# Linear-attention mix of a graph layer: its k side moved from the head stage into the steps of the message stage

## The chip, the cores and the metric

The kernel runs on one core of a Trainium2 chip. The metric is the device time of one execution in microseconds (us); less is better. A core has five engines, which run their own instruction streams and meet at semaphores: PE (TensorE, matmuls), DVE (VectorE), ACT (ScalarE), POOL (GpSimd) and SP (SyncE, which here only issues DMAs), and 16 DMA engines that share the transfers of all queues. The SBUF is the on-chip memory of 128 partitions, PSUM the banks into which PE writes.

## What is computed

2500 nodes of 512 features and 80 000 edges pass through one layer: the input is normalized to xn, and an attention over the edges (GNN) and a linear attention over the nodes (mix) are both added to x; a mixture of experts follows, which the change doesn't touch.

```python
xn = _layernorm(x)
x = x + gnn(xn, src, dst) + mix(xn)
# gnn, 8 heads of 64
h_e = jnp.einsum('nf,hfd->hnd', xn, W_e)
h_r = jnp.einsum('nf,hfd->hnd', xn, W_r)
alpha = leaky_relu(score(h_r, src, dst), 0.2)
ex = jnp.exp(alpha.T - m[src])
denom = jax.ops.segment_sum(ex, src, num_segments=N)[src]
msg = (ex / (denom + 1e-16))[:, :, None] * transpose(h_e[:, dst], (1, 0, 2))
gnn = jax.ops.segment_sum(msg, src, num_segments=N)
# mix, 8 heads, slices of 32
q = softmax(x_mid @ Wq, axis=-1)      # x_mid = xn @ W_in + b_in, by heads
k = softmax(x_mid @ Wk, axis=-2)      # over the nodes
kv = jnp.einsum('bhns,bhnc->bhsc', k, x_mid @ Wv)
mix = jnp.einsum('bhns,bhsc->bhnc', q, kv) @ W_out + b_out
```

## The kernel before, in words

All is float32. Nodes are handled in NB = 20 tiles of L = 125, edges sorted by source in 336 groups of two tiles of 128. The functions run one after the other; a function starts on all engines when every engine, SP's waits among them, has ended the one before.

- **sort_and_project** (L110) is the head. A loop over the 20 node tiles projects xn to the row of h_r (`row_v`, with 8 columns of score terms: 520 floats), to h_e (`row_e`, 512 floats), and to q and k of the mix, while the edges are sorted between the tiles. SP stores `target_rows`, `message_rows` and `source_parts` (h_r once more, as three bfloat16 parts, 381 KB a tile) in DRAM, L271 to L277, then the sort's results and `local_ids`, and loads W_out (L279 to L281). Behind the loop stands the **mix tail**: ACT takes the exp of all k (`kt_all`), PE turns each k tile (L787), DVE normalizes x once more to `xn` (L498), PE sums k times xn over the tiles (L799), then come the division by k's sums, Wv (L811), W_out, and for each tile q times the result (L827), which DVE adds to `x_sb` (L625). k's softmax runs over all nodes, so its sum is not there before the last tile. During the tail SP loads the `source_parts` back into SBUF (L288).
- **score_edges** (L978) goes through the 336 groups: POOL gathers two tiles of `target_rows` (2080 bytes a row, L1082), PE, DVE and ACT make the scores.
- **softmax_weights** (L1204) makes the weights ex of all edges and zeroes the sums.
- **gather_messages** (L1322), the message stage, goes through the 336 groups again. `in_turns` sets the order of each engine's steps by hand: a step's first number is how many groups it runs behind. POOL gathers two tiles of `message_rows` (2048 bytes a row, L1364) into one of six buffers; DVE makes a one-hot matrix of the local source node (L1381) and multiplies the rows by the weights (L1385, which ACT has laid into PSUM, L1424); PE adds the messages by node into `ps_sum` (L1409) and, from the same one-hot, the weights into `ps_den` (L1410); DVE adds both to the sums of the group's node tile two groups later (L1395, L1397):

```python
v.tensor_tensor(messages[h][:, :, :].rearrange("p j (h d) -> p (j h) d", d=D),
                rows[q % RING][:, :, :].rearrange("p j (h d) -> p (j h) d", d=D),
                of_group.unsqueeze(2).broadcast_to([P, PAIR, D]), ALU.mult).then_inc(messages_set, 1)
in_turns(TURNS, ((0, weigh), (2, add_up)), TURN)
nc.tensor.matmul(ps_sum[h][:, :], onehot[h][:, j, :], messages[h][:, j, :], start=j == 0, stop=j == GROUP - 1)
```

- **route_and_share** (L1429) divides the sums by the denominators, adds them to x and goes on to the experts.

## Time and profile before

| | |
|---|---|
| median of 3 runs (lowest to highest) | 2792.01 us (2790.37 to 2794.05) |
| the profiled execution: its own time, span, mean TensorE clock | 2791.45 us, 2789.6 us, 0.949 |
| busy, share of the span: PE, DVE, ACT, POOL | 87%, 79%, 25%, 53% |
| head stage with the mix tail, from the start to | 500.7 us |
| score stage | 500.7 to 1480.6 us |
| softmax of the weights | 1480.6 to 1623.5 us |
| message stage | 1623.5 to 2474.8 us |
| routing and experts | 2474.8 to 2789.6 us |

The shares are averages over stages that have different bounds; each stage is read for itself. Times in the views count from the span's start. The clock is the part of TensorE's full clock that was granted: 1.00 is 2.4 GHz, 0.50 is 1.2 GHz.

### The profile page before, as it was taken

How to read it: one execution, taken by the hardware profiler on the slowest of the kernel's cores; microseconds unless marked ns; L12 is line 12 of the kernel's file. 1: busy time of each engine (PE TensorE's matmuls, PEld its weight loads, DVE VectorE, ACT ScalarE, POOL GpSimd, SP SyncE). 2: the span in 40 equal slices, each digit the busy share in tenths (PEclk: the TensorE clock that was granted, in tenths of full speed). 3: DMA queues.
4: the chain of work that ended last, by engine and by line, in shares of the span. 5: the costliest groups of instructions: out<-in, count | busy, mean ns of one | idle time of the engine just before them, and what ended most of it. 6: DMA issues, size and time to landing. Idle time of an engine off the chain costs nothing. (4 is left out here: it accounts for less than half of the span.)

```text
span 2789.6 us, 44192 instructions
## 1 busy us (share of the span) xinstructions
PE 2415.7 (87%) x13440; PEld 1517.2 (54%) x13440; DVE 2216.5 (79%) x3894; ACT 704.5 (25%) x1473; POOL 1485.0 (53%) x1568
## 2 busy tenths in 40 slices
PE   3799989899999999999992078999999999968898
PEld 3466554577777777777771044545444554445343
DVE  6677844699999999999998988888888888875222
ACT  1333331244444444444441010000000000013221
POOL 2223310566666666666660057777777777731353
PEclk8899999999999999999996579999999999988999
DMA  4121122688888888888875157777777777774343
GB/s 148 34 62 60 59 87 97 178 221 229 227 224 226 227 220 228 227 222 227 228 218 190 40 147 210 210 211 210 211 211 211 211 211 211 210 239 133 105 130 88
DMA packets 171945, 490.77 MB, mean 176 GB/s; under 512 B 39194, under 2 KB 47290, under 8 KB 169934
## 3 DMA queue, kind: packets, MB, share of 16 engines
q0 software_dynamic: 117200, 384.69, 49.3%
q1 hardware_dynamic: 40228, 77.23, 8.5%
q10 hardware_dynamic: 14298, 26.03, 2.9%
q8 instruction: 125, 2.05, 0.3%
q14 instruction: 94, 0.77, 0.1%
HBM read 440.04 MB, written 49.72 MB: 176 GB/s over the span
## 5 line engine op out<-in xcount | busy, mean ns | idle before, releaser
L1082 POOL DMA_INDIRECT rows_v<-target_rows,edge_dst x672 | 636.7, 948 | 437.6 <-ACT edge_terms L1188 177.6
L1364 POOL DMA_INDIRECT rows_e<-message_rows,edge_dst x672 | 635.2, 945 | 357.2 <-issue 199.5
L1409 PE MATMUL ps_sum<-messages,node_onehot 128*125 128x512 f32 x1344 | 741.2, 641 | 86.2 <-DVE messages L1385 80.9
L1131 PE MATMUL ps_u<-edge_space,source_onehot_t 125*128 x4032 | 524.7, 276 | 11.2 <-DVE source_onehot_t L1093 7.2
L1385 DVE TENSOR_TENSOR messages<-rows_e,ps_beside 128x1024 f32<-128x1024 f32 x336 | 409.6, 1219 | 108.9 <-DMA rows_e<-message_rows,edge_dst 105.8
L1182 ACT ACTIVATE w_abs<-ps_w 128x1024 f32<-128x1024 f32 x336 | 344.2, 1025 | 555.1 <-PE ps_w L1146 555.1
L1099 DVE TENSOR_TENSOR rows_v<-rows_v,ps_u 128x520 f32<-128x520 f32 x672 | 435.3, 688 | 61.1 <-PE ps_u L1131 55.4
L1113 DVE SCALAR_TENSOR_TENSOR w_abs<-w_abs,corner 128x512 f32<-128x512 f32 x672 | 472.8, 744 | 0.9 <-ACT w_abs L1182 0.9
L1410 PEld LDWEIGHTS ps_den<-edge_space,node_onehot 128*125 128x125 f32 x1344 | 254.2, 189 | 328.2 <-issue 328.2
L1131 PEld LDWEIGHTS ps_u<-edge_space,source_onehot_t 125*128 125x128 bf16 x4032 | 379.9, 97 | 94.8 <-issue 17.8
L1146 PE MATMUL ps_w<-ident,rows_v 128*128 128x128 f32 x2688 | 360.6, 277 | 0.2 <-ACT w_abs L1182 0.2
L1146 PEld LDWEIGHTS ps_w<-ident,rows_v 128*128 128x128 f32 x2688 | 290.4, 141 | 126.5 <-DVE rows_v L1099 104.0
L1409 PEld LDWEIGHTS ps_sum<-messages,node_onehot 128*125 128x125 f32 x1344 | 200.4, 189 | 107.3 <-DVE messages L1385 103.8
L1395 DVE TENSOR_TENSOR edge_space<-ps_sum,edge_space 125x512 f32 x336 | 229.9, 684 | 1.2 <-PE ps_den L1410 0.9
L1424 ACT COPY ps_beside<-edge_space 128x96 f32<-128x96 f32 x56 | 13.5, 243 | 805.2 <-DVE messages L1385 800.4
L1410 PE MATMUL ps_den<-edge_space,node_onehot 128*125 128x8 f32 x1344 | 190.0, 214 | 0.0
L1157 PE MATMUL ps_heads<-w_abs,head_weight 128*32 128x512 f32 x1344 | 179.0, 605 | 2.8 <-DVE w_abs L1113 2.8
L332 POOL TENSOR_TENSOR squares<-row_v 125x512 f32<-125x512 f32 x20 | 21.0, 1052 | 221.9 <-ACT row_v L916 221.9
L1381 DVE TENSOR_TENSOR node_onehot<-ps_beside,edge_local 128x250 f32<-128x250 f32 x336 | 137.0, 408 | 0.4 <-ACT ps_beside L1424 0.4
L1318 PE MATMUL ps_weight_t<-ident,alpha 128*128 128x128 f32 x42 | 10.4, 426 | 119.3 <-ACT alpha L1303 119.0
L1193 ACT COPY score<-ps_heads 128x512 f32<-128x512 f32 (+1 forms) x210 | 106.2, 529 | 2.9 <-PE ps_heads L1157 2.9
L1841 PE MATMUL ps_up<-up_t,token_x_t 128*128 x216 | 101.4, 613 | 1.2 <-ACT token_x_t L1884 0.8
(395 smaller groups left out, 2288.4 us busy)
## 6 DMA issues: line engine op xcount, KB each, us to landing
edge_ids<-local_ids ACTq DMA_DIRECT2D x84, 250.0 KB
rows_v<-target_rows,edge_dst POOLq DMA_INDIRECT x672
scores<-score SPq DMA_DIRECT2D x672, 16.0 KB
rows_e<-message_rows,edge_dst POOLq DMA_INDIRECT x672, 3.7
up_t<-in_up_dram SPq DMA_DIRECT2D x4, 2048.0 KB, 16.9
source_parts<-edge_space SPq DMA_DIRECT2D x20, 380.9 KB
edge_space<-source_parts SPq DMA_DIRECT2D x4, 1904.3 KB
scores<-score SPq DMA_DIRECT2D x336, 8.0 KB
```

Of the source, the lines that this page charges most:

```text
L1082: nc.gpsimd.indirect_dma_start(rows[q][:, j, :], None, tab_v, bass.IndirectOffsetOnAxis(ap=edge["dst"][:, tile:tile + 1], axis=0)).then_in ...
L1099: v.tensor_tensor(w[q % RING][:, j, :].rearrange("p (a b) -> p a b", a=2), rows[q % RING][:, j, :].rearrange("p (a b) -> p a b", a=2), ps_ ...
L1113: ins = v.scalar_tensor_tensor(both, both, corner[:, c:c + 1], both, ALU.subtract, ALU.mult)
L1131: ins = nc.tensor.matmul(ps_u[j][:, half, 0:HALF], onehot_t[n // 2 % MARKS][:, n % 2, j, :], rows_of_part, start=part == 0, stop=part == P ...
L1146: ins = nc.tensor.transpose(ps_w[:, c, j * P:(j + 1) * P], w[q % RING][:, j, c * P:(c + 1) * P], ident[:, :])
L1157: ins = nc.tensor.matmul(strip, head_weight[:, c, :], z[pair % PAIRS][:, c, :, :].rearrange("p i e -> p (i e)"), start=True, stop=True)
L1182: sc.activation(w_abs[h][:, :, n % 2, :], ps_w[:, :, :], ACT.Abs).then_inc(abs_set, 1)
L1364: nc.gpsimd.indirect_dma_start(rows[q][:, j, :], None, tab_e, bass.IndirectOffsetOnAxis(ap=edge["dst"][:, tile:tile + 1], axis=0)).then_in ...
L1385: v.tensor_tensor(messages[h][:, :, :].rearrange("p j (h d) -> p (j h) d", d=D), rows[q % RING][:, :, :].rearrange("p j (h d) -> p (j h) d ...
L1395: v.tensor_tensor(total, ps_sum[q % BUFS][:, :], total, ALU.add)
L1409: nc.tensor.matmul(ps_sum[h][:, :], onehot[h][:, j, :], messages[h][:, j, :], start=j == 0, stop=j == GROUP - 1)
L1410: ins = nc.tensor.matmul(ps_den[h][:, 0:HEADS], onehot[h][:, j, :], tile_weights[:, DS(n * GROUP + j, 1), :].rearrange("p o h -> p (o h)") ...
```

## The change

- The mix tail leaves the head. In the loop ACT writes each tile's q and k into `qt_tile` and `kt_tile` (two buffers each), and SP stores them in DRAM (`mix_queries`, `mix_keys`, 125 KB a tile each; `store_q` two tiles late). W_v, which is worked out in the head, goes to DRAM too (`mix_values`, 1 MB). The greatest k (`k_max`) and the normalization's numbers stay in SBUF.
- The three source parts are written straight to where the score stage reads them (`parts`); `source_parts` and its reloads are gone. To make room the head has a space of its own (`head_space`). Fifteen small DVE instructions on the attention vectors, which stood in the mix tail, become `weigh_vectors` in the loop, at t = 3.
- A row of `message_rows` has 65 columns per head, the last one 1.0 (2080 bytes): times the weight it is the weight itself, so `ps_sum` holds the denominators. `ps_den`, its matmuls and DVE's addition are gone; a sum is two halves of 260 columns in two banks, with SUMS = 2 buffers, added one group later instead of two.
- ACT makes the one-hot: abs(column - local node) for each tile, then relu(1 - that), in MARKS = 4 buffers; it lays the weights of 28 groups at a time.
- The mix becomes steps between the groups of the message stage, by `mix_tile`: a k tile every 6 groups from group 16 (ACT exp_k, PE turn_k, ACT keep_k, DVE sums and normalization, PE add_kxn), the products with W_v and W_out from group 139 to 154, and from group 156 a row tile every 6 groups (PE mix_row, DVE add_mix). SP loads what they need.

```diff
@@ sort_and_project
+            def store_q(t):
+                sp.wait_ge(qt_kept, t + 1)
+                sp.dma_start(tab_q[t * P:(t + 1) * P, :], qt_tile[t % 2][:, :, :].rearrange("p g n -> p (g n)")).then_inc(qt_out[t % 2], 16)
...
                 sp.dma_start(tab_e[cols(t), :], row_e[0:L, t % 2, :]).then_inc(rows_out[t % 2], 16)
+                if t >= 2:
+                    store_q(t - 2)
+                sp.wait_ge(qk_kept, t + 1)
+                sp.dma_start(tab_k[t * P:(t + 1) * P, :], kt_tile[t % 2][:, :, :].rearrange("p g n -> p (g n)")).then_inc(kt_out[t % 2], 16)
                 sp.wait_ge(u_set, t + 1)
                 sp.dma_start(tab_v[cols(t), :], row_v[t % 2][0:L, :]).then_inc(rows_out[t % 2], 16)
-                sp.wait_ge(part2_set, t + 1)
-                sp.dma_start(tab_parts[cols(t), :], row_parts[t % 2].rearrange("p s c -> p (s c)")).then_inc(rows_out[t % 2], 16)
...
-            sp.dma_start(w_out, a["L0_mix_W_out"].rearrange("(k p) f -> p k f", p=P)).then_inc(w_out_in, 16)
+            for t in range(NB - 2, NB):
+                store_q(t)
...
-            for t in range(NB):
-                dve.wait_ge(mix_done, t + 1)
-                v.tensor_tensor(x_sb[:, t, :], (ps_xt, ps_qk, ps_sq)[t % 3][0:L, :], x_sb[:, t, :], ALU.add).then_inc(mix_added, 1)
...
-                sc.copy(row_parts[t % 2][:, n, 0:F], source_row).then_inc(kept, 1)
+                sc.copy(parts[:, t, n, 0:F], source_row).then_inc(kept, 1)
...
-                sc.copy(row_e[0:L, t % 2, :], ps_he[0:L, :]).then_inc(he_kept, 1)
+                sc.copy(row_e[0:L, t % 2, :].rearrange("p (h x) -> p h x", h=HEADS)[:, :, 0:D], ps_he[0:L, :].rearrange("p (h d) -> p h d", h=HEADS)).then_inc(he_kept, 1)
@@ gather_messages
+    MIX_FROM, MIX_EVERY = 16, 6
+    KEYS_DONE = MIX_FROM + MIX_EVERY * NB
+    ROWS_FROM = KEYS_DONE + 20
...
-    BUFS, RING, TURN = 3, 6, 12
+    BUFS, SUMS, RING, TURN, MARKS, LAID = 3, 2, 6, 12, 4, 28
...
+        def mix_tile(n, begin, after):
+            t, left = divmod(n - begin - after, MIX_EVERY)
+            return t if left == 0 and 0 <= t < NB else None
...
-                v.tensor_tensor(onehot[h][:, :, :], node_row[q // RING].unsqueeze(1).broadcast_to([P, GROUP, L]),
-                                edge["local"][:, DS(n * GROUP, GROUP)].unsqueeze(2).broadcast_to([P, GROUP, L]), ALU.is_equal)
...
-            in_turns(TURNS, ((0, weigh), (2, add_up)), TURN)
+                total = sums[:, DS(b, 1), :].rearrange("p o (i x) -> p (o i) x", i=2)
+                v.tensor_tensor(total, ps_sum[q % SUMS][:, :, 0:HALF], total, ALU.add).then_inc(added, 1)
...
+            in_turns(TURNS, ((0, weigh), (1, add_up), (1, mix_step)), TURN)
...
-                at_least(pe, added, n - BUFS + 1)
+                at_least(pe, added, n - SUMS + 1)
                 for j in range(GROUP):
-                    nc.tensor.matmul(ps_sum[h][:, :], onehot[h][:, j, :], messages[h][:, j, :], start=j == 0, stop=j == GROUP - 1)
-                    ins = nc.tensor.matmul(ps_den[h][:, 0:HEADS], onehot[h][:, j, :],
...
+                    for half in range(2):
+                        ins = nc.tensor.matmul(ps_sum[q % SUMS][:, half, 0:HALF], onehot[q % MARKS][:, j, :], messages[q % BUFS][:, j, half * HALF:(half + 1) * HALF],
+                                               start=j == 0, stop=j == GROUP - 1)
...
+            def add_kxn(t):
+                pe.wait_ge(m["k_kept"], t + 1)
+                pe.wait_ge(m["xk_set"], t + 1)
+                for g in range(2):
+                    ins = nc.tensor.matmul(ps_acc[g][:, :], k_rows[t % 2][:, g * P:(g + 1) * P], xn[t % 2][:, :], start=t == 0, stop=t == NB - 1)
+                ins.then_inc(m["kxn_added"], 1)
...
+            def distances(n, q, turn):
+                at_least(act, summed, n - MARKS + 1)
...
+                    ins = sc.activation(onehot[q % MARKS][:, j, :], row[:, 0:L], ACT.Abs, bias=edge["local"][:, tile:tile + 1], scale=-1.0)
```

How the instructions stand, in three places. SP's queue at the end of the head, before: the stores of the last tile, the sort's results, W_out (loaded into `sort_rows`), then the reloads.

```order
L275 DMA target_rows<-row_v1 125x520 [waits u_set]
L277 DMA source_parts<-edge_space 125x1560 [waits part2_set]
L279 DMA sorted_records<-edge_space 112x3x256 [waits map_done]
L280 DMA local_ids<-edge_space 112x3x256
L281 DMA sort_rows<-in_L0_mix_W_out_dram 128x4x512
L288 DMA edge_space<-source_parts 125x5x1560 [waits qk_done,merged_out,rows_out1,rows_out0]
L288 DMA edge_space<-source_parts 125x5x1560 x3
```

And now:

```order
L274 DMA message_rows<-row_e 125x520 [waits he_kept]
L270 DMA mix_queries<-qt_tile1 128x250 [waits qt_kept]
L278 DMA mix_keys<-kt_tile1 128x250 [waits qk_kept]
L280 DMA target_rows<-row_v1 125x520 [waits u_set]
L282 DMA sorted_records<-head_space 112x3x256 [waits map_done]
L283 DMA local_ids<-head_space 112x3x256
L270 DMA mix_queries<-qt_tile0 128x250 [waits qt_kept]
L270 DMA mix_queries<-qt_tile1 128x250 [waits qt_kept]
```

The store of the source parts, W_out and the reloads are gone; two stores of q stand last, and in each tile a store of q and one of k stand between the two stores of rows.

DVE in the message stage, one group before (`edge_space` holds the sums; the ISA rows and TENSOR_LOAD read the group's node tile into a register and wait):

```order
L1381 TENSOR_TENSOR node_onehot1<-ps_beside0,edge_local 128x250 [waits weights_laid,e_summed]
L1385 TENSOR_TENSOR messages1<-rows_e4,ps_beside0 128x1024 [waits e_gathered4]
L1391 TENSOR_LOAD group_block
L1391 ISA x2
L1395 ISA [waits e_added,e_summed]
L1395 TENSOR_TENSOR edge_space<-ps_sum1,edge_space 125x512
L1397 ISA
L1397 TENSOR_TENSOR denominators<-ps_den1,denominators 125x8
```

And now, a group with a mix step:

```order
L1319 TENSOR_TENSOR messages0<-rows_e0,ps_beside 128x1040 [waits e_gathered0,e_summed]
L1324 TENSOR_LOAD group_block
L1324 ISA x2
L1328 ISA [waits e_added,e_summed]
L1328 TENSOR_TENSOR edge_space<-ps_sum1,edge_space 125x520
L1348 TENSOR_REDUCE k_sums<-kt_in1 128x2 [waits k_exped]
L1351 TENSOR_SCALAR xn_again0<-x_sb,moments,rstd 125x512 [waits kxn_added]
```

The one-hot and the denominators have left DVE; in one group of six a reduction and a normalization stand behind the addition.

PE in the message stage, one group before:

```order
L1409 MATMUL ps_sum0<-messages0,node_onehot0 125x512 [waits e_added,messages_set]
L1410 MATMUL ps_den0<-edge_space,node_onehot0 125x8
L1409 MATMUL ps_sum0<-messages0,node_onehot0 125x512
L1410 MATMUL ps_den0<-edge_space,node_onehot0 125x8
```

And now, from a group with turn_k to one with add_kxn:

```order
L1397 MATMUL ps_sum1<-messages2,node_onehot1 125x260 [waits e_added,messages_set,onehot_set]
L1397 MATMUL ps_sum1<-messages2,node_onehot1 125x260 x3
L1405 MATMUL ps_mix<-ident,kt_in2 125x128 [waits k_kept,k_exped]
L1405 MATMUL ps_mix<-ident,kt_in2 125x128
L1397 MATMUL ps_sum0<-messages0,node_onehot2 125x260 [waits e_added,messages_set,onehot_set]
L1397 MATMUL ps_sum0<-messages0,node_onehot2 125x260 x3
L1397 MATMUL ps_sum1<-messages1,node_onehot3 125x260 [waits e_added,messages_set,onehot_set]
L1397 MATMUL ps_sum1<-messages1,node_onehot3 125x260 x3
L1412 MATMUL ps_acc0<-xn_again0,k_rows0 128x512 [waits xk_set,k_kept]
L1412 MATMUL ps_acc1<-xn_again0,k_rows0 128x512
```

Four matmuls of a group became four of 260 columns, each of which now also waits for ACT's one-hot, and the steps of a k tile stand behind the groups.

## Rows read from the trace of the kernel before

**Rows 1.** stretches: us, busy PE, PEld, DVE, ACT, POOL, PEclk, DMA share, GB/s
```profile
398.30:500.70 102.40, 88.86 (x252) 43.74 (x251) 38.87 (x63) 15.50 (x33) 0.00 (x0) 0.92 0.27 98
500.70:1480.60 979.90, 970.48 (x8072) 692.62 (x8073) 913.88 (x1505) 462.75 (x874) 636.74 (x672) 0.99 0.82 223
...
1623.50:2474.80 851.30, 769.32 (x2688) 420.26 (x2688) 740.74 (x1344) 13.44 (x57) 635.19 (x672) 0.99 0.72 208
```

**Rows 2.** POOL gather, line 1364: duration, idle before it, who waits
```profile
L1364 POOL DMA_INDIRECT rows_e<-message_rows,edge_dst x672: 942/946/956, 1623.5 to 2462.1; - x168
...
  issue: 199.5, 655
...
  DVE messages L1385: 105.8, 223
```

**Rows 3.** timeline of POOL, start of the score stage: start, us, instruction
```profile
504.23 0.95 POOL L1082 DMA_INDIRECT rows_v<-target_rows,edge_dst  x1 [0.30 <-issue]
505.48 0.95 POOL L1082 DMA_INDIRECT rows_v<-target_rows,edge_dst  x1 [0.30 <-issue]
```

**Rows 4.** timeline of SP's DMA issues where the projection loop ends: start, us
```profile
397.25 0.34 SPq L277 DMA_DIRECT2D source_parts<-edge_space  x1
...
398.05 1.90 SPq L280 DMA_DIRECT2D local_ids<-edge_space  x1
399.99 2.12 SPq L281 DMA_DIRECT2D sort_rows<-in_L_mix_W_out_dram  x1
408.28 0.27 SPq L288 DMA_DIRECT2D edge_space<-source_parts  x1
```

**Rows 5.** waits of SP between 300 and 520 us: total, times, longest
```profile
SPq L285 <- DMA local_ids<-edge_space: 6.0, 1, 6.0
```

**Rows 6.** timeline where the mix tail ends and the score stage begins
```profile
498.93 0.69 DVE L625 TENSOR_TENSOR x_sb<-ps_qk,x_sb 125x512 f32<-125x512 f32 x1 [1.02 <-PE ps_qk L827]
500.68 0.67 ACTq L1175 DMA_DIRECT2D edge_ids<-local_ids  x2
```

**Rows 7.** the same view of 200 to 250 us, in the projection loop
```profile
200.00:250.00 50.00, 46.93 (x232) 31.94 (x231) 37.75 (x96) 17.78 (x44) 14.51 (x13) 1.00 0.20 59
```

**Rows 8.** timeline of one group in the message stage
```profile
2001.05 1.22 DVE L1385 TENSOR_TENSOR messages<-rows_e,ps_beside 128x1024 f32<-128x1024 f32 x1 [0.18 <-DMA rows_e<-message_rows,edge_dst]
...
2002.19 0.68 DVE L1395 TENSOR_TENSOR edge_space<-ps_sum,edge_space 125x512 f32 x1
...
2002.33 1.12 PE L1409 MATMUL ps_sum<-messages,node_onehot 128*125 128x512 f32 x2
2002.79 0.16 DVE L1397 TENSOR_TENSOR denominators<-ps_den,denominators 125x8 f32 x1
...
2002.86 0.41 DVE L1381 TENSOR_TENSOR node_onehot<-ps_beside,edge_local 128x250 f32<-128x250 f32 x1
```

**Rows 9.** timeline of PE, matmuls of 264 columns at either clock
```profile
2489.30 3.72 PE L1657 MATMUL ps_hidden_gate<-gate_up_t,edge_local 128*125 128x264 f32 x8
...
2493.28 1.95 PE L1657 MATMUL ps_hidden_gate<-gate_up_t,edge_dst 128*125 128x264 f32 x8
```

**Rows 10.** groups of instructions: busy us, mean ns | idle before
```profile
L498 DVE TENSOR_SCALAR xn<-x_sb,moments,rstd 125x512 f32<-125x512 f32 x40 | 29.6, 744 | 33.0 <-PE ps_he L799 30.6 <-DVE sort_rows L362 0.6 <-DVE edge_space L362 0.2
...
L827 PE MATMUL ps_xt<-row_e,qt_all 128*125 128x512 f32 x28 | 13.3, 596 | 1.2 <-ACT row_e L972 1.2
...
L894 ACT ACTIVATE q_exp<-q_exp 125x256 f32<-125x256 f32 x20 | 8.3, 417 | 1.8 <-DVE q_exp L505 1.8
```

**Rows 11.** the gathers' DMA queue (packets, MB, share), 1623-2480, then 501-1480 us
```profile
q0 software_dynamic: 53760, 176.20, 71.6%
...
q0 software_dynamic: 53760, 178.96, 68.0%
```

**Rows 12.** stretches at the start of the message stage, same columns
```profile
1629.60:1636.00 6.40, 6.40 (x13) 3.28 (x13) 4.03 (x7) 0.00 (x0) 4.73 (x5) 0.50 0.71 213
1636.00:1642.00 6.00, 6.00 (x23) 3.34 (x24) 5.41 (x9) 0.00 (x0) 4.74 (x5) 1.00 0.70 209
```

More of the change, by code:

```diff
@@ L621, in _ @@
[L621 to L625 removed]
+            v.tensor_scalar(k_max[:, :], k_max[:, :], -1.0, None, ALU.mult)
         @block.tensor
@@ L1201, in _, with softmax_weights @@
             in_turns(TURNS, ((9, magnitudes), (9, collect), (0, fetch_ids), (13, keep_scores)), TURN)
-def softmax_weights(nc, const, scores, keys, keys_in, carry, weights, from_left, sums, denominators):
+def softmax_weights(nc, const, scores, keys, keys_in, carry, weights, from_left, sums):
     with ExitStack() as ctx:
@@ L1319, in _, with gather_messages @@
                 ins.then_inc(turned[b % 2], 1)
-def gather_messages(nc, const, edge, group_block, weights, tab_e, sums, denominators):
-    row = const["row"]
-    BUFS, RING, TURN = 3, 6, 12
+def gather_messages(nc, a, const, edge, mix, group_block, weights, tab_e, sums, x_sb, tab_k, tab_q, tab_wv):
+    row, col, ones, ident = (const[k] for k in ("row", "col", "ones", "ident"))
+    MIX_FROM, MIX_EVERY = 16, 6
+    KEYS_DONE = MIX_FROM + MIX_EVERY * NB
+    ROWS_FROM = KEYS_DONE + 20
+    assert ROWS_FROM + MIX_EVERY * NB + 6 <= GROUPS
+    BUFS, SUMS, RING, TURN, MARKS, LAID = 3, 2, 6, 12, 4, 28
     TURNS = GROUPS // TURN
-    assert TURNS * TURN == GROUPS and TURN == 2 * RING
+    HALF = EW // 2
+    assert TURNS * TURN == GROUPS and TURN == 2 * RING and TURN % MARKS == 0
     with ExitStack() as ctx:
@@ L1345, in gather_messages @@
-        ps_beside = [ctx.enter_context(nc.psum_tensor(f"ps_beside{h}", [P, 512], F32)) for h in range(2)]
-        laid = [one[:, 0:RING * PAIR] for one in ps_beside]
-        node_row = [one[:, RING * PAIR:RING * PAIR + L] for one in ps_beside]
-        rows_laid, weights_laid = sem("node_rows_laid"), sem("weights_laid")
+        rows = [sb(f"rows_e{q}", [P, GROUP, EW]) for q in range(RING)]
+        messages = [sb(f"messages{h}", [P, GROUP, EW]) for h in range(BUFS)]
+        onehot = [sb(f"node_onehot{h}", [P, GROUP, L]) for h in range(MARKS)]
@@ new lines, in mix_step @@
+            def mix_step(n, q, turn):
+                t = mix_tile(n, MIX_FROM, 1)
+                if t is not None:
+                    turn_k(t)
+                t = mix_tile(n, MIX_FROM, 3)
+                if t is not None:
+                    add_kxn(t)
+                t = mix_tile(n, ROWS_FROM, 0)
+                if t is not None:
+                    mix_row(t)
+                if KEYS_DONE + 5 <= n < KEYS_DONE + 7:
+                    turn_kxn(n - KEYS_DONE - 5)
+                elif KEYS_DONE + 9 <= n < KEYS_DONE + 11:
+                    project_kv(n - KEYS_DONE - 9)
+                elif KEYS_DONE + 15 <= n < KEYS_DONE + 17:
+                    project_out(n - KEYS_DONE - 15)
@@ L1429, in route_and_share @@
-def route_and_share(nc, a, const, ffn, x_sb, sums, denominators, spare, raw_space, idle, tokens, tab_x, tab_r, residual_out, experts_in):
+                if n % LAID == 0:
+                    size = min(LAID, GROUPS - n)
+                    at_least(act, messages_set, n)
+                    sc.copy(laid[:, 0:size * PAIR], tile_weights[:, n * GROUP:(n + size) * GROUP, :].rearrange("p j h -> p (j h)")).then_inc(weights_laid, 1)
+            def distances(n, q, turn):
+                at_least(act, summed, n - MARKS + 1)
+                for j in range(GROUP):
+                    tile = n * GROUP + j
+                    ins = sc.activation(onehot[q % MARKS][:, j, :], row[:, 0:L], ACT.Abs, bias=edge["local"][:, tile:tile + 1], scale=-1.0)
+                ins.then_inc(distance_set, 1)
@@ new lines, in marks, with exp_k @@
+            def marks(n, q, turn):
+                at_least(act, distance_set, n + 1)
+                one = onehot[q % MARKS][:, :, :].rearrange("p j l -> p (j l)")
+                sc.activation(one, one, ACT.Relu, bias=ones[:, 0:1], scale=-1.0).then_inc(onehot_set, 1)
+            def exp_k(t):
+                act.wait_ge(kt_in[t % TILES], 16 * (t // TILES + 1))
+                for g in range(2):
+                    ins = sc.activation(kt[t % TILES][:, g, :], kt[t % TILES][:, g, :], ACT.Exp, bias=mix["k_max"][:, g:g + 1])
+                ins.then_inc(m["k_exped"], 1)
@@ L1436, in route_and_share @@
+            in_turns(TURNS, ((0, lay_weights), (0, distances), (1, marks), (1, mix_step)), TURN)
+def route_and_share(nc, a, const, ffn, x_sb, sums, spare, raw_space, idle, tokens, tab_x, tab_r, residual_out, experts_in):
     ident, tri, ones, row, eps = (const[k] for k in ("ident", "tri", "ones", "row", "eps"))
```

440 lines of the change are left out of this document (231 added, 209 removed).

## The prediction, as it was made before the changed kernel ran

> **What bounds the kernel now.** First I read the table of stretches [rows 1]: it cuts the span where one function hands over to the next. The stretch from 398.3 to 500.7 us is the mix tail that the change takes away: 102.4 us, with POOL idle and DVE busy for 38.87 us of it, so nobody hides it. The score stage (979.9 us) is PE's: 970.48 us busy. The message stage (851.3 us) is the one that takes the mix in. There PE is busy for 769.32 us, DVE for 740.74, ACT for 13.44 and POOL for 635.19, and from shares alone one would call PE the bound.
>
> The gather's own line says otherwise [rows 2]. Its 672 instructions start from 1623.5 to 2462.1 us, one per 1.25 us, which is 838.6 of the stage's 851.3 us. Before 655 of them POOL was idle for "issue", 199.5 us in all or 0.30 us each, which is no wait on another engine. DVE, on the other hand, waited 223 times for gathered rows, 105.8 us in all. So POOL's issue sets the pace, two gathers or 2.5 us per group of 256 edges, and DVE and PE run behind it. Is the 0.30 us a queue that is full? At the start of the score stage, where few gathers have been issued, the starts are as far apart: 504.23 and 505.48, the same 0.95 + 0.30 [rows 3]. I take it as the price of issuing one. The change leaves these 672 instructions alone, so the stage keeps its 840 us as long as the work per group stays under 2.5 us on each other engine.
>
> In the projection loop PE is the bound: 46.93 of 50 us busy at full clock, DVE 37.75, ACT 17.78, DMA share 0.20 [rows 7].
>
> **Part 1: the tail goes.** The score stage begins 1.06 us after the last mix addition ends (498.93 + 0.69 to 500.68) [rows 6]. After the change its start waits for SP's last stores instead. Today SP issues source_parts at 397.25, local_ids at 398.05 and the 1 MB of W_out at 399.99, then waits 6.0 us for local_ids and goes on at 408.28 [rows 4, 5]. In the change the 381 KB of source_parts and W_out are gone, and two q stores of 125 KB stand behind local_ids; the four reloads of source_parts that stand at 408.28 are gone too. Bounds: if landing costs nothing, the issues (398.05 - 0.34 + 1.90 + two short ones of 0.3) end at 400.2 and the stage starts at 401.3; if local_ids lands as late as now (408.1) and the q stores 0.6 us later, at 409.8. I take 407, nearer the late end, since the only landing a row shows is 6 us behind its issue. 407 for 500.7 is **-93.7 us** (bounds -99.4 and -90.9).
>
> **Part 2: the loop.** Parts written in place save a transfer and no instruction; k and q stores add 40 DMAs on SP's queue, which is otherwise idle between waits. POOL fills the ones of row_e once, before the loop. The 15 small instructions of weigh_vectors now stand at t = 3 on DVE: at the price of the smallest DVE row, 0.16 us [rows 8], 2.4 us. PE's busy share covers it, and if the cover were gone it costs these 2.4 us. What could be late: SP waits in program order, so a target_rows store now stands behind a k store's wait for ACT, and ACT's copy of the tile after next waits for that store. It has two tiles of time. **0** (bounds -5, a quarter of PE's idle 3.07 us per 50 over 300 us, and +3).
>
> **Part 3: the message stage, engine by engine, per group of 2.5 us.**
> - POOL: the same two gathers. Rows of 2080 instead of 2048 bytes.
> - DVE today: 1.22 + 0.68 + 0.16 + 0.41 = 2.47 us, a little less as they overlap [rows 8]. The denominators (0.16) and the one-hot (0.41) go; messages and sums widen by 1040/1024: 1.24 + 0.69 = 1.93. Once in six groups a mix step comes on top: a normalization of 0.74 [rows 10] and a reduction of 128x250, for which the one-hot's 0.41 is the nearest row, so 1.15/6 = 0.19. Later it is one addition of 0.69 in six. Together 2.12: **DVE gets looser**, by 0.35 us.
> - PE today: per tile 1.12 for the sums [rows 8] and a denominator pass; 769.32/336 = 2.29 per group [rows 1]. Afterwards two tiles in two halves of 260 columns, 8 passes: the nearest row is 8 passes of 264 columns, 1.95 us at full clock [rows 9]. The k side adds, per six groups, two matmuls of 512 columns, each two records of 0.596 [rows 10], 2.4 us, and two short transposes, at most 0.5. So 1.95 + 0.48 = 2.43, just under 2.5; the passes overlap a little, so nearer 2.3. A group with the two matmuls lasts 4.35 us on PE, 1.85 over its period; the three message buffers (7.5 us) and six row buffers take that up.
> - ACT: two distances and one Relu per group. The nearest row is 128 lanes of 256 elements, 0.417 [rows 10], so at most 1.25, plus 0.2 for the k side. It has been idle.
> - DMA: the mix's loads are 7 MB over 840 us, beside 176 MB of gathers [rows 11] (40 tiles of 125 KB and two weights of 1 MB).
>
> So POOL's pace stands: **-1 us** for the 4.9 us of waits that a faster DVE shortens. Bounds: -5 if all of them go; upwards, 40 long PE groups (20 k tiles, 20 rows) are 1.85 us late each; if the cover fails for one in six, +12. The tail of 12.7 us behind the last gather (2462.1 to 2474.8) stays. The memset of the sums gains 160 columns, 0.1 us.
>
> The gathers' queue is where the wider row could bite. It took 71.6% of 857 us for 53760 rows of 2048 bytes, 614 us per engine, and 68.0% of 979 us, 666 us, for as many rows of 2080 bytes in the score stage [rows 11]: 8.5% more for 1.6% more bytes. The 666 us stay under 838, so I cost them at nothing; that they are not 624, as the bytes alone would have it, is what gives rival 2 its price. The Trainium skill, page "DMA: Bandwidth & Descriptors", section "How a descriptor splits into AXI transactions", speaks against rows of this width: a piece that doesn't start on a 256-byte border pays for the bytes from that border on, and rows 2080 bytes apart mostly start off it. An estimate by that page is 7% more, 657 us, against the 8.5% that this trace measures.
>
> **Sum.** The profiled execution took 2791.45 us (span 2789.6; the median of the runs is 2792.01, 0.02% above, so no correction). 2791.45 - 93.7 + 0 - 1 + 0.1 = **2697 us**.
>
> **The rivals.**
> 1. *PE's clock falls in the message stage* (ends slower). At its start the trace has a stretch at half clock: PEclk 0.50, 1.2 GHz, from 1629.6 to 1636.0, while PE is busy for all 6.40 us; then 1.00 [rows 12]. After the change PE has no denominator passes and longer holes. At 1.2 GHz the 8 passes take 3.72 us [rows 9], a group with its share of mix 4.0 or more, and PE takes the lead from POOL: 336 x 4.0 = 1344 us, 493 more, about 3190 us. It turns the sign once the stage passes 851 + 94 = 945 us, 2.81 us per group, that is if (2.81 - 2.5)/(4.0 - 2.5), some 21% of the groups, run at the low level. Against it: at the low level PE has no holes, and in rows 12 the level rose after just that. 4%. The Trainium skill, "TensorE: Matmul & The Clock Gate", Part 1, calls the half level the default that recent activity releases; by that rule fewer passes are a risk, and rows 12 show the release.
> 2. *The gathers become DMA-bound.* If their landing paced the stage, 8.5% of 851 is 72 us: 2769. Against it, 666 of 838 us; for it, the mix's loads meet the gathers, and DVE's 105.8 us of waits. 4%.
> 3. *The mix steps stand in line.* PE's turn_k waits for ACT's exp, add_kxn for ACT's copy and DVE's normalization, and PE runs in order, so a late step holds the edges behind it. If each of 40 steps cost a group's 2.5 us, the stage takes 100 us back: about 2797, no change. The steps are three groups apart in the table, which speaks against it. 3%.
> 4. *The 0.30 us is a full queue after all*, and drains with faster consumers. PE bounds then at 2.35 per group: -50, 2648. Rows 3 speak against it. 3%.
> 5. *The loop pays*: one tile loses 1 us on the new waits, +20: 2717. 8%, within the range.
>
> **The numbers.** 78% for the forecast, 8 for rival 5, 4, 4, 3 and 3 for the others. A measurement of this kernel tells some 0.2%, 5.6 us, from no change. Faster: all but rivals 1 and 3, less one point for what no row shows, 0.92; same 0.03; slower 0.05. The range: 2684 (part 1 at its early bound, -5.7, the loop's -5 and some of the -4) to 2722 (+2.8, +12 and +3 give 2715, the loop's +20 with some of them a little more).
>
> **What would show it.** Right: in the table of stretches the score stage begins near 407 and lasts 980 us; in the message stage gathers start 1.25 us apart, POOL's idle time is "issue", DVE is busy for about 85% and PE for 90% at PEclk 0.99, and the gathers' queue takes near 666 us. Wrong: POOL waiting for messages for more than 15 us (rivals 1 and 3; PEclk tells which), messages waiting for rows much over 106 us with a queue near 100% (rival 2), gathers closer than 1.25 us (rival 4), or a projection loop that ends after 402 (rival 5).

## The result and the profile after

The changed kernel takes 2691.75 us (median of 8 runs, 2689.86 to 2694.91) against 2793.03 before: 0.9637 of it, 95% interval 0.9627 to 0.9648. That is 5 us under the forecast of 2697, inside its range. The profiled execution took 2691.82 us with a span of 2690.0. So the sum is close. The terms are less close than the sum, and this is what the experiments are about.

The table of stretches of the changed kernel, with the stages of [rows 1], the softmax, and then the first moments of the message stage:

```profile
0.00:397.80 397.80, 315.09 (x1482) 212.36 (x1482) 282.26 (x724) 123.14 (x290) 111.42 (x100) 0.92 0.23 70
397.80:1377.50 979.70, 972.00 (x8069) 692.58 (x8070) 913.20 (x1504) 462.12 (x874) 635.98 (x672) 0.99 0.82 223
...
1520.10:2372.90 852.80, 726.71 (x2938) 535.95 (x2938) 650.24 (x750) 381.87 (x1084) 636.53 (x672) 0.98 0.78 219
2372.90:2690.00 317.10, 259.95 (x872) 141.01 (x872) 116.91 (x226) 72.67 (x168) 101.97 (x123) 0.91 0.42 137
```

The table cuts a little beside the stages' first instructions. To subtract, take the same instruction in both kernels: ACT's first load of edge ids for the score stage (500.68 before) and POOL's first gather for the message stage (1623.5 before). Now they stand here:

```profile
397.30 1.22 ACTq L1087 DMA_DIRECT2D edge_ids<-local_ids  x3
...
1520.76 0.94 POOL L1305 DMA_INDIRECT rows_e<-message_rows,edge_dst  x1 [152.84 <-POOLq L1123]
```

So the head ends 103.4 us earlier, score and softmax take 0.6 us more, the message stage 852.2 instead of 851.3, the end 317.1 instead of 314.8. -103.4 + 0.6 + 0.9 + 2.3 = -99.6, which is 2690.0 - 2789.6. (The 852.8 of the table counts from SP's first load, as the stage times of the experiments below do.) The last 2.3 us lie in a stage that the change hardly touches; in nine other profiled runs of this study that compute all of the layer it was 314.6 to 317.3, so they are within its spread; score and softmax took 1121.2 to 1123.1 us in the runs, so the 0.6 us are too.

The message stage by its gathers, as in [rows 2]:

```profile
L1305 POOL DMA_INDIRECT rows_e<-message_rows,edge_dst x672: 942/946/1284, 1520.8 to 2360.7; - x168
...
  issue: 193.1, 634
  POOLq L1123: 152.8, 1
  DVE messages L1319: 11.3, 37
...
  DVE messages L1319: 72.4, 90
```

The gathers still start 1.25 us apart: 839.9 us from first to last, 838.6 before. The stage has gained 20 k tiles, 20 row tiles and the products with W_v and W_out, and is 0.9 us longer. The 37 waits for messages are no new stall: 11.3 us are 0.31 each, the same hole as "issue", put down to DVE because its release fell into it. The kernel before has such waits too, 0.31 us each:

```profile
  DVE messages L1385: 4.9, 16
```

With them, POOL's idle time between gathers is 204.4 us before (199.5 + 4.9) and 204.4 us now (193.1 + 11.3): in neither kernel does a wait for another engine add to the pace. DVE waited less for rows than before (72.4 against 105.8 us). What is new in this row is the longest gather, 1284 ns instead of 956.

One late group, from the timeline, as in [rows 8]:

```profile
2355.02 1.24 DVE L1319 TENSOR_TENSOR messages<-rows_e,ps_beside 128x1040 f32<-128x1040 f32 x1
...
2355.95 0.69 ACT L1478 ACTIVATE node_onehot<-iota_row,edge_local 128x125 f32<-128x125 f32 x2 [0.67 <-PE ps_sum L1397]
2356.18 0.69 DVE L1328 TENSOR_TENSOR edge_space<-ps_sum,edge_space 125x520 f32 x1
...
2356.36 1.99 PE L1397 MATMUL ps_sum<-messages,node_onehot 128*125 128x260 f32 x8 [0.45 <-issue]
2356.54 0.49 ACT L1484 ACTIVATE node_onehot<-node_onehot,ones 128x250 f32<-128x250 f32 x1
```

DVE 1.24 + 0.69, PE 1.99 for eight passes, ACT 0.69 + 0.49: the prices of the prediction (1.24, 0.69, 1.95, at most 1.25). By the table of stretches PE is busy for 85% of the stage and DVE for 76%; the forecast had 90 and 85, since it spread the steps over all groups, took little overlap off and priced the steps too high on PE. A k tile took 2.26 us (37.6 + 7.6 over 20 tiles) instead of 2.9, a row tile 1.88 instead of 2.4:

```profile
L1412 PE MATMUL ps_acc<-xn_again,k_rows 125*128 125x512 f32 x80 | 37.6, 592 | 0.0
...
L1405 PE MATMUL ps_mix<-ident,kt_in 128*125 128x128 f32 x40 | 7.6, 273 | 0.0
```

The gathers' DMA queue in that stage (1520 to 2375 us), as in [rows 11]:

```profile
q0 software_dynamic: 53760, 178.96, 74.4%
```

74.4% of 855 us are 636 us per engine, not the 666 that the score stage's row had promised: 3.6% more than for rows of 2048 bytes, against the prediction's estimate of 7% (657) from the Trainium skill, "DMA: Bandwidth & Descriptors", section "How a descriptor splits into AXI transactions". The measurement decides here: rows of the same width cost less in the message stage than in the score stage. There other transfers take 14% of the engines' time, here 3%; whether that is the cause, no run here shows. Rival 2 was further off than its price said.

PE's clock, in stretches at the start of the stage, as in [rows 12]:

```profile
1526.00:1540.00 14.00, 8.96 (x27) 7.04 (x28) 6.95 (x8) 3.15 (x9) 10.65 (x12) 0.63 0.95 327
1540.00:1560.00 20.00, 18.33 (x79) 13.84 (x79) 17.60 (x20) 10.43 (x30) 15.12 (x17) 1.00 0.77 213
```

It rises within the first 20 us and stays: 0.98 over the stage, with PE busy for 85% of it instead of 90%. Rival 1 did not come.

### The profile page after: what moved, and what is told of

Its sections match the earlier page's. It is cut to its first block and busy times, and to the rows that moved or that the text cites. A ratio compares the mean times of both kernels' runs of the same rounds, so it can differ in the third digit from the quotient of the medians.

```text
span 2690.0 us, 44317 instructions
## 1 busy us (share of the span) xinstructions
PE 2289.3 (85%) x13440; PEld 1591.6 (59%) x13440; DVE 2087.9 (78%) x3245; ACT 1056.9 (39%) x2469; POOL 1485.9 (55%) x1567
## 5 line engine op out<-in xcount | busy, mean ns | idle before, releaser
L1305 POOL DMA_INDIRECT rows_e<-message_rows,edge_dst x672 | 636.5, 947 | 357.2 <-issue 193.1
L1397 PE MATMUL ps_sum<-messages,node_onehot 128*125 128x260 f32 x2688 | 652.5, 393 | 129.9 <-issue 63.5
L1397 PEld LDWEIGHTS ps_sum<-messages,node_onehot 128*125 128x125 f32 x2688 | 492.1, 190 | 295.2 <-issue 143.4
L1319 DVE TENSOR_TENSOR messages<-rows_e,ps_beside 128x1040 f32<-128x1040 f32 x336 | 413.6, 1231 | 74.9 <-DMA rows_e<-message_rows,edge_dst 72.4
L1478 ACT ACTIVATE node_onehot<-iota_row,edge_local 128x125 f32<-128x125 f32 x672 | 230.6, 391 | 321.6 <-PE ps_sum L1397 321.6
L1328 DVE TENSOR_TENSOR edge_space<-ps_sum,edge_space 125x520 f32 x336 | 233.9, 696 | 127.4 <-PE ps_sum L1397 126.9
L1484 ACT ACTIVATE node_onehot<-node_onehot,ones 128x250 f32<-128x250 f32 x336 | 164.1, 489 | 0.0
L1105 ACT COPY score<-ps_heads 128x512 f32<-128x512 f32 (+1 forms) x210 | 105.8, 527 | 2.9 <-PE ps_heads L1069 2.9
L1891 DVE SCALAR_TENSOR_TENSOR swiglu_gate<-swiglu_gate,ps_up 128x256 f32<-128x256 f32 x27 | 11.4, 421 | 109.2 <-ACT swiglu_gate L1978 109.2
L715 PE MATMUL ps_hr<-head_space,xn_t 128*125 128x512 f32 x160 | 76.9, 625 | 20.1 <-ACT xn_t L814 20.1
```

Of the source, the lines that this page charges most:

```text
L1305: nc.gpsimd.indirect_dma_start(rows[q][:, j, :], None, tab_e, bass.IndirectOffsetOnAxis(ap=edge["dst"][:, tile:tile + 1], axis=0)).then_in ...
L1319: v.tensor_tensor(messages[h][:, :, :].rearrange("p j (h x) -> p (j h) x", h=HEADS), rows[q % RING][:, :, :].rearrange("p j (h x) -> p (j ...
L1328: v.tensor_tensor(total, ps_sum[q % SUMS][:, :, 0:HALF], total, ALU.add).then_inc(added, 1)
L1397: ins = nc.tensor.matmul(ps_sum[q % SUMS][:, half, 0:HALF], onehot[q % MARKS][:, j, :], messages[q % BUFS][:, j, half * HALF:(half + 1) * ...
L1478: ins = sc.activation(onehot[q % MARKS][:, j, :], row[:, 0:L], ACT.Abs, bias=edge["local"][:, tile:tile + 1], scale=-1.0)
```

## Where the head's 10 us more came from

The score stage starts at 397.3, while the prediction took 407 and held 401.3 for the earliest. The loop itself is as long as before: its 20 copies into row_v on ACT start over 280.2 us in the kernel before and 280.1 in the changed one. They start earlier. First the kernel before (the line, its count, durations, first and last start), then the changed one:

```profile
L916 ACT COPY row_v<-ps_hr x20: 586/586/587, 90.8 to 371.0; 125x512 f32<-125x512 f32 x20
```

```profile
L848 ACT COPY row_v<-ps_hr x20: 585/585/587, 83.0 to 363.1; 125x512 f32<-125x512 f32 x20
```

7.8 us are won ahead of the loop, where the prediction has no term at all. The timeline of ACT ahead of its first copy, in the kernel before and then in the changed one, shows the candidate:

```profile
7.05 8.95 ACTq L842 DMA_DIRECT2D edge_space<-in_L_gnn_W_r_dram  x1
16.03 8.81 ACTq L843 DMA_DIRECT2D b_out_row<-in_L_mix_b_out_dram  x1
24.87 1.28 ACT L848 ACT_TABLE_LOAD   x1 [24.87 <-issue]
26.17 0.59 ACT L848 COPY qt_all<-ps_xt 128x512 f32<-128x512 f32 x1
```

```profile
6.79 8.98 ACTq L771 DMA_DIRECT2D head_space<-in_L_gnn_W_r_dram  x1
15.80 1.28 ACT L776 ACT_TABLE_LOAD   x1 [15.80 <-issue]
17.09 0.58 ACT L776 COPY edge_space<-ps_xt 128x512 f32<-128x512 f32 x1
```

The mix tail needed b_out, and its load of 2 KB stood on ACT's queue ahead of all of ACT's computing. Its issue took 8.81 us, and nothing on ACT began before it was through. The change moved that load with the mix. Experiments 1 and 2 test whether it alone is the cause.

## The experiments

Runs are compared with the kernel before on the same chip, which took 2794.34 to 2796.42 us there. The changed kernel's 2691.75 us was measured beside 2793.03, so a difference of 1 to 3 us from it tells nothing by itself; for such differences the stages of the profiles are compared. All profiles are of one execution.

**1. b_out_moved: that load alone.** In the kernel before:

```diff
-            act.dma_start(b_out_row[:, :], a["L0_mix_b_out"].rearrange("(o f) -> o f", o=1)).then_inc(w_out_in, 16)
...
             sp.dma_start(w_out, a["L0_mix_W_out"].rearrange("(k p) f -> p k f", p=P)).then_inc(w_out_in, 16)
+            sp.dma_start(b_out_row[:, :], a["L0_mix_b_out"].rearrange("(o f) -> o f", o=1)).then_inc(w_out_in, 16)
```

> The kernel before with one line moved: the 2 KB load of b_out stands on SP's queue behind W_out instead of on ACT's queue ahead of ACT's first copy. Theory: in the profile of before that DMA instruction holds ACT for 8.81 us (16.03 to 24.84) ahead of its first copy, so the fold of the weights and the whole projection loop start late; moved, the first row_v copy comes at about 83 us instead of 90.8 and the execution takes about 2784 us, 8 less. Rival: the 7.8 us that the change gained ahead of the loop come from its other edits there (fewer index fills, buffers in other places), or another engine is late next: then the first row_v copy stays near 90.8 and the time near 2792.

Measured: 2786.21 us, 0.9968 of the kernel before (0.9955 to 0.998), 8.6 us less. On SP's queue the issue took 0.55 us. The row_v copies:

```profile
L916 ACT COPY row_v<-ps_hr x20: 586/586/587, 83.9 to 364.1; 125x512 f32<-125x512 f32 x20
```

**2. b_out_back: the load put back into the changed kernel.**

```diff
                 act.dma_start(w.rearrange("p h k d -> p h (k d)"), a[name].rearrange("h (p k) d -> p h (k d)", k=KF)).then_inc(landed, 16)
+            act.dma_start(b_out_head[:, :], a["L0_mix_b_out"].rearrange("(o f) -> o f", o=1)).then_inc(b_out_in, 16)
```

> The changed kernel with the 2 KB load of b_out put back on ACT's queue at the place it had before (into a tile that nothing reads; the mix still uses its own load). Theory: the first row_v copy goes from 83.0 back to about 90.8 us and the time from 2691.8 to about 2699.5. Rival: no change.

Measured: 2700.22 us, 0.9664 of before (0.9648 to 0.968), 8.5 more than the changed kernel's 2691.75, or 7.5 by the two ratios.

```profile
L850 ACT COPY row_v<-ps_hr x20: 585/585/586, 91.2 to 371.4; 125x512 f32<-125x512 f32 x20
```

From both sides the one load is worth 7 to 8 us at the first row_v copy (83.0 to 91.2, 90.8 to 83.9). Of the 101 us gained, 7 to 8 are thus no part of what the change was about, and the kernel before could have had them with one line moved.

**3. steps_out: the message stage without the mix.**

```diff
-            in_turns(TURNS, ((0, weigh), (1, add_up), (1, mix_step)), TURN)
+            in_turns(TURNS, ((0, weigh), (1, add_up)), TURN)
...
-            in_turns(TURNS, ((0, add_edges), (0, mix_step)), TURN)
+            in_turns(TURNS, ((0, add_edges),), TURN)
```

(ACT's steps and SP's loads are gone in the same way.)

> The changed kernel without the mix steps and their loads in the message stage; the mix is left out of the output. Theory: the gathers' issue on POOL paces the stage, so it stays at 851 to 852 us (852.8 with the steps); the steps cost no more than 1.3 us, the difference of the gathers' own duration. Rival: the steps delay PE and DVE (PE takes up to 4.35 us in a long group), and the stage shrinks by 5 to 12 us.

Measured: 2691.87 us, the changed kernel's time. The gathers, now at line 1290:

```profile
L1290 POOL DMA_INDIRECT rows_e<-message_rows,edge_dst x672: 942/947/958, 1520.0 to 2359.7; - x168
```

839.7 us from first to last, 839.9 with the steps; the stage takes 852.7 us, 852.8 with them. So the stage is not paced by the steps, and rival 3, steps that stand in line, is out. That the mix costs nothing in its new place can't be said from this one pair: in four other profiles with the same message stage (experiments 2, 8, 9 and 11) the gathers took 842.2 to 842.9 us. POOL's idle time between gathers is 204.4 to 204.5 us there too; 9 to 13 gathers had themselves become longer, which experiments 6 and 7 explain. So the mix costs up to some 3 us, and the changed kernel's own profile was a lucky one.

**4. one_gather: how much cover is left.** From the seventh group on one gather per group instead of two; the second half of the rows is stale, so the message sums are not those of the edges.

```diff
-                for j in range(GROUP):
+                for j in range(GROUP if n < RING else 1):
```

> The changed kernel with one gather per group instead of two in the message stage from the seventh group on: the second tile of a group takes the rows that an earlier gather left in its buffer, so the message sums are wrong by that. All other work, the mix steps among it, is the same. Theory: the gathers' issue sets the stage's 852.8 us; with half of it gone the stage falls to the next bound, which by the prediction's prices is PE: 336 groups of 1.95 to 2.0 us, 20 k tiles and 20 rows of 2.4 to 2.9, some 770 to 800 us. Rival: the gathers' issue only seemed to set the pace, PE with its steps or the line from ACT's one-hot over PE to DVE does, and the stage stays above 835 us.

Measured: 2647.66 us (0.9474 of before, 0.9455 to 0.9493). The stage falls to 810.7 us, and POOL now waits for others:

```profile
L1305 POOL DMA_INDIRECT rows_e<-message_rows,edge_dst x342: 940/944/1023, 1521.5 to 2316.4; - x171
...
  DVE messages L1319: 462.8, 321
```

Both halves matter. The gathers did set the pace, and the next bound is only 42 us, 5%, behind. The run halves the rows moved as well, so alone it doesn't tell POOL's issue from the transfers. Against the transfers stand the queue's 74.4%, POOL's 0.30 us ahead of every gather, and the 1.25 us that lie between the first gathers of a stage too [rows 3]. (Rival 4 needed gathers closer than 1.25 us apart, of which the changed kernel has none.) The starts of the messages (DVE, line 1319) show where it is close: 2.13 us per group where no step runs (groups 276 to 330), 2.46 on the k side (16 to 76), 2.40 on the rows (156 to 276), and 2.68 in the twenty groups with the products (136 to 156). At POOL's 2.5 us the k side has 0.04 us to spare. That pace is not PE's work alone. On the k side, from 1567 to 1714 us, no engine is full:

```profile
1567.00:1714.00 147.00, 132.28 (x535) 98.31 (x536) 117.65 (x140) 70.90 (x210) 56.44 (x60) 0.99 0.43 117
```

PE is busy for 90% of the time, 2.21 us per group, so the prediction's "nearer 2.3" was the better of its two figures and 2.43 was too much. The rest is waits between ACT, PE and DVE, as the rival had it for the bound as a whole; which of them ends last was not tested. For the same reason the floor of 770 to 800 us for this run was too low: a group without steps takes 2.13 and not PE's 1.99.

**5. steps_dense: twice as many steps per group.**

```diff
-    MIX_FROM, MIX_EVERY = 16, 6
+    MIX_FROM, MIX_EVERY = 16, 3
```

> The changed kernel with a mix step every 3 groups instead of every 6 (the k side in groups 16 to 76, the rows in 60 groups from 96). Theory: at 6 the steps fit beside the gathers, at 3 they don't: PE has 1.99 + (2.4 + 0.55)/3 = 2.97 us of work per group on the k side and 2.79 on the rows against 2.5, so 120 groups lose 0.3 to 0.5 us each, and the stage grows by 30 to 50 us, the kernel to 2720 to 2740 us. Rival: PE overlaps the passes so well, or the buffers hold so much, that the stage stays within 5 us of 852.8.

Measured: 2714.39 us (0.9711 of before, 0.9695 to 0.9727), 22.6 more than the changed kernel; the stage takes 876.5 us, 23.7 more. Less than the 30 to 50 expected, but far beyond the rival's 5. The k side ran at 2.91 us per group (2.97 expected) and lost 60 x 0.41 = 25 us; the rows, at 2.54 from group 96 to 156, lost next to nothing, where 2.79 was expected. POOL's idle time between gathers rose from 204.4 to 227.8 us, which is the loss. That 2.91 lies near 2.97 is luck: PE was busy for 2.51 us per group there, and the rest is again waits between the engines. So the spacing of 6 is what keeps the k side hidden, and rows could stand closer.

**6. onehot_dve: the one-hot back on DVE.**

```diff
+                v.tensor_tensor(onehot[q % MARKS][:, :, :], node_row.unsqueeze(1).broadcast_to([P, GROUP, L]),
+                                edge["local"][:, n * GROUP:(n + 1) * GROUP].unsqueeze(2).broadcast_to([P, GROUP, L]), ALU.is_equal).then_inc(onehot_set, 1)
...
-            in_turns(TURNS, ((0, lay_weights), (0, distances), (1, marks), (1, mix_step)), TURN)
+            in_turns(TURNS, ((0, lay_weights), (1, mix_step)), TURN)
```

> The changed kernel with the one-hot made by DVE in one instruction per group, as before, instead of by ACT in three (weights laid for 24 groups at a time, so that the row of column numbers fits beside them). Theory: DVE then has about 2.2 us per group, 2.4 on the k side, which is still under the gathers' 2.5, so stage and time stay (within 3 us). Rival: DVE, which also waits for PE's sums one group behind, becomes the bound on the k side, and the stage grows by 10 us or more.

Measured: 2694.42 us (0.9643 of before, 0.9627 to 0.9659), 2.7 us more than the changed kernel, which the intervals don't tell apart. The stage takes 858.3 us, 5.5 more: between the theory's 3 and the rival's 10. POOL waited for DVE's messages for 4.0 us in 13 waits, again 0.31 each, so it is not DVE's load. The gathers themselves had become longer, 642.3 us busy instead of 636.5. In the timeline of POOL the long ones come 15.3 us apart, six groups, three of them here:

```profile
1652.30 1.26 POOL L1305 DMA_INDIRECT rows_e<-message_rows,edge_dst  x1 [0.30 <-issue]
...
1667.63 1.27 POOL L1305 DMA_INDIRECT rows_e<-message_rows,edge_dst  x1 [0.30 <-issue]
...
1682.99 1.25 POOL L1305 DMA_INDIRECT rows_e<-message_rows,edge_dst  x1 [0.30 <-issue]
```

Every one of the 19 gathers of 0.97 us or more lies beside one of the 20 normalizations on DVE. In the changed kernel there are seven such gathers, all beside one, 1.2 us more than the median in all; the longest, POOL and then DVE:

```profile
1859.11 1.28 POOL L1305 DMA_INDIRECT rows_e<-message_rows,edge_dst  x1 [0.30 <-issue]
```

```profile
1858.83 0.74 DVE L1351 TENSOR_SCALAR xn_again<-x_sb,moments,rstd 125x512 f32<-125x512 f32 x1
1859.99 1.24 DVE L1319 TENSOR_TENSOR messages<-rows_e,ps_beside 128x1040 f32<-128x1040 f32 x1 [0.42 <-DMA rows_e<-message_rows,edge_dst]
```

The kernel before and steps_out, which have no such instruction in the stage, have no such gather.

**7. onehot_dve_xn_act: the same with the normalization on ACT.**

```diff
-                v.tensor_scalar(xn[t % 2][:, :].rearrange("n (k p) -> n k p", k=KF), x_sb[:, t, :].rearrange("n (p k) -> n k p", k=KF),
-                                mix["moments"][:, t, 0:1], mix["rstd"][:, t:t + 1], ALU.subtract, ALU.mult).then_inc(m["xk_set"], 1)
...
+                sc.activation(xn[t % 2][:, :].rearrange("n (k p) -> n k p", k=KF), x_sb[:, t, :].rearrange("n (p k) -> n k p", k=KF),
+                              ACT.Identity, bias=shift[:, t:t + 1], scale=mix["rstd"][:, t:t + 1]).then_inc(m["xk_set"], 1)
```

> The kernel with the one-hot on DVE, and the second normalization of x (xn_again, 20 tiles) moved from DVE to ACT, as one instruction with a scale and a bias per node. In the run before, all 19 gathers that took 0.97 us or more lay beside a normalization on DVE, 6.0 us in all, and the stage had grown by 5.5 us. Theory: that normalization, which reads and writes SBUF alone, holds POOL's gather up; without it on DVE no gather takes over 0.97 us, and the stage goes from 858.3 back to 852 to 853 us. Rival: the gathers are long because DVE is busier, whatever it does: long gathers stay, 858.

Measured: 2689.3 us (0.9619 of before, 0.9605 to 0.9634).

```profile
L1306 POOL DMA_INDIRECT rows_e<-message_rows,edge_dst x672: 942/946/955, 1521.6 to 2360.2; - x168
```

No long gather is left, the gathers span 838.6 us as in the kernel before, and the stage takes 850.9 us, a little under the 852 expected. DVE is still busy for 741.2 us of the stage, against 650.2 in the changed kernel, so a busier DVE is not the reason. So the normalization on DVE holds POOL up, and the one-hot could have stayed on DVE.

**8. w_r_later: the other DMA ahead of ACT's first copy.** In the changed kernel:

```diff
                 sc.copy(w_in_t[:, c, :], banks[c][:, :]).then_inc(w_in_kept, 1)
+            act.dma_start(w_r.rearrange("p h k d -> p h (k d)"), a["L0_gnn_W_r"].rearrange("h (p k) d -> p h (k d)", k=KF)).then_inc(w_r_in, 16)
```

> The changed kernel with the load of W_r issued by ACT behind its first four copies instead of ahead of them. Theory: that DMA instruction holds ACT for 8.98 us (6.79 to 15.77) as the one of b_out did; moved, ACT's first copy comes at about 9 instead of 17.1, the loop starts about 7 us earlier and the time is about 2685. Rival 1: the loop's start is then set by something else (the load of the attention vectors, which lands at 19.75 us, or the sort on DVE), and less than 2 us are won. Rival 2: W_r lands too late for POOL's products, and the loop starts later.

Measured: 2687.18 us (0.9618 of before, 0.9602 to 0.9634). ACT's first copy came at 8.47 us, but the first row_v copy at 78.6 instead of 83.0: 4.4 us won, between the theory's 7 and rival 1's 2. PE shows the next wait at once:

```profile
15.67 1.62 PE L622 MATMUL ps_xt<-wqk,edge_space 128*128 128x128 f32 x6 [4.67 <-DMA b_in_col<-in_L_mix_b_in_dram]
```

**9. ids_early: SP's stores of the sort's results a tile's wait earlier**, on top of w_r_later.

```diff
+                if t == NB - 1:
+                    sp.wait_ge(map_done, 1)
...
                 sp.wait_ge(u_set, t + 1)
```

> The changed kernel with W_r loaded behind ACT's first copies, as in the run before, and SP's stores of the sorted records and of local_ids ahead of its wait for the last row tile instead of behind it. Theory: their 4 us ahead make the score stage start 1 to 4 us earlier after the loop's end: about 2684 us. Rival: the last store of q, which is issued at the same time as before, ends last: no change from 2687.

Measured: 2687.44 us (0.9616 of before, 0.96 to 0.9632), no gain over w_r_later that can be told. The score stage's first gather did come 32.8 us behind the last row_v copy, where w_r_later has 34.8. But the loop started 0.5 us later than there (79.1 against 78.6) and the last stage took 1.8 us more, both within what such profiles differ by. The message stages are alike: 842.9 us of gathers against 842.2, with twelve long ones in each.

**10, 11. all_three and after_again.** All_three is ids_early with the normalization on ACT (the edit of 7).

> The changed kernel with W_r loaded behind ACT's first copies, SP's stores of the sort's results ahead of its wait for the last row tile, and xn_again on ACT. Theory: 4 us from the first, 2 from the second (the score stage began 32.8 us behind the last row_v copy instead of 35.0), 1 to 3 from the third: about 2684 us, 7 to 8 less than the changed kernel on the same chip. Rival: ACT, with one more instruction on the k side, delays the one-hot, and PE and the stage grow by more than the gathers win.

> The changed kernel as it is, on the same chip as the two others of this call, so that they are compared with it and not only with the kernel before: 0.9637 of before, within its interval, for every theory.

Measured on one chip: all_three 2683.26 us (2682.51 to 2685.66; 0.96 of before, 0.9587 to 0.9613), after_again 2692.67 us (2691.37 to 2695.4; 0.9633, 0.962 to 0.9647). All_three is 9.4 us faster than the changed kernel, with no run of one within the range of the other; 7 to 8 were expected.

```profile
L1308 POOL DMA_INDIRECT rows_e<-message_rows,edge_dst x672: 942/946/956, 1514.8 to 2353.6; - x168
```

Again no long gather, 838.8 us; after_again had nine, and 842.7. The spans of the two profiles differ by 9.3 us: 3.9 in the message stage, 2.1 ahead of the loop (80.2 against 82.3), 2.0 between the loop and the score stage, and 1.3 in stages that the edits don't touch. So the total is near what was expected, but the first term is half of its 4 us and the third above its range of 1 to 3. ACT's extra instruction cost nothing that shows. This is the fastest version of this study.

## Why the prediction came out as it did, step by step

- **What bounds the message stage** (POOL's issue of 672 gathers, not PE with its larger busy share): right, shown by experiments 3 and 4 and by POOL's idle time. With half the gathers the stage shrinks; without the mix steps it does not; and between gathers POOL idles for 204.4 us in both kernels.
- **Part 1, the tail** (-93.7 us): the mechanism was right and the size off. The start came 103.4 us earlier, outside the bounds of -99.4 to -90.9. Take off the 7.8 us ahead of the loop, and the stage starts at 405.1 on the old clock, where the prediction put 407. That part stands, though not by the landing that it named: SP's last wait is 2.5 us for a store of q, whose two issues took 3.08 us, and not one for local_ids. The 6.0 us that the prediction read as a landing behind its issue are only the wait, which began at 402.1, when the issue of W_out ended.
- **Part 2, the loop** (0): the loop is as long as before, 280.1 against 280.2 us, so the new stores and waits of SP and the small DVE instructions are covered as argued, and rival 5 is out. **The step that failed** is that part 2 began at the loop. Among the things that left the head with the mix was a DMA issue on ACT, and the prediction, which lists what the change removes on SP, did not ask what was queued behind it on ACT. It was in the trace: 8.81 us, with all of ACT's work behind. Experiments 1 and 2 give 6.9 and 8.2 us for it.
- **Part 3** (-1 us): +0.9. The 4.9 us of waits that a faster DVE was to shorten were no waits, but 16 times the 0.31 us of an issue, so neither the -1 nor the bound of -5 was there to be had. Nor did a wait of DVE, PE or ACT add anything. The 20 normalizations on DVE made seven gathers longer, 1.2 us, and 9 to 13 in the other profiles of this stage, 2.1 to 3.6 us; experiment 7 removes this. The prediction had priced these 20 instructions on DVE alone and not for POOL. Its upper bound of 12 rested on long PE groups, which did not break through at this spacing; experiment 5 shows that they do at half of it.
- **The gathers' queue** (666 us, hidden): hidden, but 636 us.
- **The sum** is 5 us off and not 10 by luck: the head came 9.7 us better than forecast (7.8 ahead of the loop, 1.9 behind it), and small terms made up for half of that, 1.8 us in the message stage and 2.9 us in stages that the change hardly touches. By the prediction's own test ("gathers 1.25 us apart, idle time issue, PEclk 0.99") the stage behaves as forecast; "starts near 407" missed.

## What to carry to other kernels

A serial tail (here 102 us) was well placed beside a stage that an engine's issue rate bounds; what decides is the per-group time of each other engine with the moved steps in it, and a run with half of the bounding work shows how much of that cover is left. When something moves out of a stage, list every instruction it takes along on every queue, and ask of each DMA issue what stood behind it on the engine that issues it. Before a step goes to DVE beside POOL's gathers, look at what it reads: 20 small instructions that DVE itself hides cost POOL 1 to 6 us here.

## What the hardware showed that was not expected

- A DMA issue can hold a computing engine for microseconds, even for 2 KB: that took 8.81 us on ACT, and 0.55 us on SP's queue at the head's end (experiment 1). How long seems set by what was queued ahead: W_r's issue began at 6.79 us in the changed kernel and took 8.98, and when it began at 11.04 it took 4.52, so both ended near 15.7. That the queue was full is the likely reason, but no row here shows a queue's filling.
- DVE's normalization (one tensor from SBUF, result to SBUF, a scale and an offset per node) lengthened a gather's POOL instruction from 0.946 to as much as 1.28 us in the changed kernel and 1.43 us in two other runs (steps_dense, after_again). Where all gathers run, 7 to 19 gathers beside 20 normalizations were so; why not all, no run here shows. DVE's message multiplication, which has one operand in PSUM, ran beside gathers all the time without that. The Trainium skill, "GPSIMD Engine Reference", section "1. Specifications", says that POOL shares its SBUF interfaces with VectorE and that they contend when VectorE reads two SBUF inputs or runs in a mode that uses two ports. This trace agrees in that an instruction of VectorE lengthens one of POOL; it has one SBUF tensor and two columns of scalars, and which of the two conditions it meets, no run here shows. In ids_early and after_again one long gather each lay beside another DVE instruction instead, the one that writes `same_head` and reads two tensors from SBUF, which fits the first condition.
